# Sixteen-wide diagonal blocks of the first two groups inverted by substitution on VectorE instead of by four join levels

## The diff under test

For the two groups of n = 0 the 16x16 diagonal blocks of both heads (64 blocks) are stored from LT to HBM in 16 transfers, read back with one block on two partitions, solved together in 15 columns of two VectorE operations each, stored, and loaded in 16 transfers onto the diagonal of XT. Levels 0 to 3 go, levels 4 to 6 stay. The preparation that stood between levels 1 to 3 is moved: on TensorE ahead of level 4, on VectorE around the solve, on ScalarE's weight scaling behind level 4. GpSimd makes only the masks of levels 4 to 6 and clears XT.

```diff
+EARLY = 4
+W0 = 1 << EARLY
+BLOCKS0 = 2 * TILES * P // W0
+SHARE0 = P // BLOCKS0
+COLS0 = W0 // SHARE0
 LN_EPS = 1e-5
...
+        Z0 = cmp1[:, :, :, :].rearrange("p t a b -> p (t a b)").rearrange("p (j i) -> p j i", j=W0)
+        halves = [cmp2[:, :, :, :].rearrange("p t a b -> p (t a b)")[:, COLS0 * W0 * i:COLS0 * W0 * (i + 1)].rearrange(
+            "p (c i) -> p c i", c=COLS0) for i in range(2)]
+        Y0, Y0t = halves
+        unit0 = R[0][:, 0, 0:COLS0 * W0].rearrange("p (c i) -> p c i", c=COLS0)
+        lt0_hbm = nc.dram_tensor("lt0_blocks", [BLOCKS0, W0 * W0], F32, kind="Internal").ap()
+        x0_hbm = nc.dram_tensor("x0_blocks", [BLOCKS0, W0 * W0], F32, kind="Internal").ap()
+        id0_hbm = nc.dram_tensor("id0_block", [W0, W0], F32, kind="Internal").ap()
+        lt_hbm = nc.dram_tensor("lt_blocks", [BLOCKS, W * W], F32, kind="Internal").ap()
+        x_hbm = nc.dram_tensor("x_blocks", [BLOCKS, W * W], F32, kind="Internal").ap()
+        id_hbm = nc.dram_tensor("id_block", [W, W], F32, kind="Internal").ap()
         gate = [sb(f"gate{h}", [P, TILES, E]) for h in range(H)]
...
         def level(n, k):
 
-            return k if type(n) is int and n == 0 else LEVELS - 1 + (LEVELS - 1 - SOLVED + 1) * (n - 1) + k - SOLVED + 1
+            return k - EARLY + 1 if type(n) is int and n == 0 else LEVELS - EARLY + (LEVELS - SOLVED) * (n - 1) + k - SOLVED + 1
 
         def solved_one(n):
 
-            return SOLVED + n
+            return SOLVED - EARLY + 1 + n
 
         col = lambda t, n, h, i: t[:, bass.ds(n * B + (TILES * h + i), 1)]
...
+            sp.dma_start(id0_hbm, ident[0:W0, 0:W0]).then_inc(unit0_flat, 16)
+            sp.wait_ge(unit0_flat, 16)
+            sp.dma_start(unit0.rearrange("p c i -> p (c i)"),
+                         id0_hbm.rearrange("(q c) i -> q (c i)", q=SHARE0).unsqueeze(0).to_broadcast([BLOCKS0, SHARE0, COLS0 * W0])
+                         ).then_inc(unit0_in, 16)
+            per = P // W0
+            for h in range(H):
+                sp.wait_ge(att[h]["LT"], 1)
+                for r in range(per):
+                    sp.dma_start(lt0_hbm.rearrange("(h t r) (j i) -> h r j t i", h=H, r=per, j=W0)[h, r],
+                                 LT[h][W0 * r:W0 * r + W0, :, W0 * r:W0 * r + W0]).then_inc(lt0_flat, 16)
+            sp.wait_ge(lt0_flat, 16 * H * per)
+            sp.dma_start(Z0.rearrange("p j i -> p (j i)"),
+                         lt0_hbm.unsqueeze(1).to_broadcast([BLOCKS0, SHARE0, W0 * W0])).then_inc(z0_in, 16)
+            sp.wait_ge(solved0, 1)
+            sp.dma_start(x0_hbm.rearrange("b (q f) -> (b q) f", q=SHARE0), Y0.rearrange("p c i -> p (c i)")).then_inc(x0_flat, 16)
+            sp.wait_ge(x0_flat, 16)
+            sp.wait_ge(xt_zero, H)
+            for h in range(H):
+                for r in range(per):
+                    sp.dma_start(XT[h][W0 * r:W0 * r + W0, :, W0 * r:W0 * r + W0],
+                                 x0_hbm.rearrange("(h t r) (c i) -> h r c t i", h=H, r=per, c=W0)[h, r]).then_inc(xt0[h], 16)
...
             pool.affine_select(out=ge_tri[:, :, :], in_=ge_tri[:, :, :], compare_op=ALU.is_ge, fill=0.0, base=0,
                                pattern=[[1, E], [-1, E]], channel_multiplier=0)
 
-            v0 = join[:, 0, :].rearrange("p (c s) -> p c s", s=2)[:, :, 1]
-            pool.affine_select(out=v0, in_=v0, compare_op=ALU.not_equal, fill=-1.0, base=0,
-                               pattern=[[-2, P // 2]], channel_multiplier=1)
-            for k in range(1, LEVELS):
+            for k in range(EARLY, LEVELS):
                 b = 1 << k
                 v = join[:, k, :].rearrange("p (c s w) -> p c s w", s=2, w=b)[:, :, 0, :]
...
                 pool.memset(S[h][:, :, :], 0.0).then_inc(zero_done, 1)
+                pool.memset(XT[h][:, :, :], 0.0).then_inc(xt_zero, 1)
 
...
 
-            def first_level(n, h):
-
-                a = att[h]
-                pool.wait_ge(a["LT"], nth(n))
-                pool.tensor_tensor(Tn[h][:, :, :], LT[h][:, :, :],
-                                   join[:, 0, :].unsqueeze(1).to_broadcast([P, TILES, P]), ALU.mult).then_inc(a["tmp0"], 1)
-                pool.wait_ge(a["tmp0"], nth(n))
-                pool.tensor_tensor(XT[h][:, :, :], Tn[h][:, :, :],
-                                   ident[:, :].unsqueeze(1).to_broadcast([P, TILES, P]), ALU.add).then_inc(a["XT0"], 1)
-
 
             pool.wait_ge(ld_ready, 3)
             log_decays(0, 1)
-            first_level(0, 1)
...
@@ -638,42 +663,38 @@
             weight_squares(0, 0)
             att_dec(0, 1, ATT_FIRST[1])
             att_v(0, 0, ATT_FIRST[0])
-            att_x0(0, 0, ATT_FIRST[0])
             att_v(0, 1, ATT_FIRST[1])
-            att_x0(0, 1, ATT_FIRST[1])
             weight_squares(0, 1)
             weight_squares(1, 0)
-            keep_rkT(1, 0)
-            act.wait_ge(rk_made, H)
-            for k in range(1, LEVELS - 1):
+            weight_squares(1, 1)
+            for h in range(H):
+                keep_rkT(1, h)
+            for h in range(H):
+                keep_rkT(2, h)
+            for h in range(H):
+                att_x0(0, h, ATT_FIRST[h])
+            for h in range(H):
+                keep_rkT(3, h)
+            for k in range(EARLY, LEVELS - 1):
                 for h in range(H):
-                    att_xt(0, h, ATT_FIRST[h], k)
-                if k == 1:
-                    weight_squares(1, 1)
-                    keep_rkT(1, 1)
-                    keep_rkT(2, 0)
+                    att_xt(0, h, ATT_FIRST[h], k, first=True)
+                if k == 4:
                     for i in range(TILES):
                         base(0, 0, i)
-                if k == 2:
-                    keep_rkT(2, 1)
-                    keep_rkT(3, 0)
                     act.wait_ge(scale_ready, 3)
                     act.wait_ge(w_squares, 4)
                     high_1(0)
                     high_1(1)
-                if k == 3:
-                    keep_rkT(3, 1)
                     high_1(2)
                     high_2(0)
+                if k == 5:
+                    gates_exp(1)
                     high_1(3)
-                if k == 4:
-                    gates_exp(1)
                     high_2(1)
                     high_1(4)
-                    high_2(2)
-                if k == 5:
-                    decays_exp(1)
-                    high_1(5)
+            decays_exp(1)
+            high_1(5)
+            high_2(2)
             att_vnew(0, 0, ATT_FIRST[0])
             high_1(6)
             high_2(3)
...
 
-                if k <= 3:
-                    read_keys(k, part)
-                if (k, part) == (2, 0):
-                    weight_bounds()
-                if (k, part) == (2, 1):
-                    weight_scales()
-                if (k, part) == (3, 0):
+                if k == 4:
+                    read_keys(3, part)
+                if (k, part) == (4, 1):
                     weight_small()
-                if (k, part) == (4, 0):
                     lengths(1)
-                if (k, part) == (4, 1):
+                if (k, part) == (5, 0):
+                    split_low(0)
                     gates_in(1)
                 if (k, part) == (5, 1):
+                    split_low(1)
+                    split_low(2)
+                if (k, part) == (6, 0):
                     gates_out(1)
-                if (k, part) in ((4, 0), (4, 1), (5, 0), (6, 0)):
-                    split_low(2 * (k - 4) + part - (k == 6))
                 if (k, part) == (6, 1):
-                    for e in range(4, 7):
+                    for e in range(3, 7):
                         split_low(e)
 
 
             att_products(0, 0, ATT_FIRST[0])
-
-            dve.wait_ge(att[0]["LT"], 1)
-            dve.wait_ge(consts, 1)
-            dve.tensor_tensor(Tn[0][:, :, :], LT[0][:, :, :], join[:, 0, :].unsqueeze(1).to_broadcast([P, TILES, P]),
-                              ALU.mult).then_inc(att[0]["tmp0"], 1)
-            dve.wait_ge(att[0]["tmp0"], 1)
-            dve.tensor_tensor(XT[0][:, :, :], Tn[0][:, :, :], ident[:, :].unsqueeze(1).to_broadcast([P, TILES, P]),
-                              ALU.add).then_inc(att[0]["XT0"], 1)
             att_products(0, 1, ATT_FIRST[1])
             for h in range(H):
                 dve.nop().then_inc(att[h]["R"], 1)
-            for k in range(1, LEVELS):
-                att_tn(0, 0, ATT_FIRST[0], k)
-                if k == 1:
-                    norms(1)
-                att_tn(0, 1, ATT_FIRST[1], k)
+            norms(1)
+            read_keys(1, 0)
+            read_keys(1, 1)
+
+            dve.wait_ge(unit0_in, 16)
+            dve.wait_ge(z0_in, 16)
+            for j in range(W0 - 1):
+                lo = j + 1 if j else 0
+                y = Y0 if j else unit0
+                link(dve.tensor_tensor(Y0t[:, :, lo:W0], Z0[:, j, lo:W0].unsqueeze(1).to_broadcast([P, COLS0, W0 - lo]),
```

(101 more changed lines are left out.)

## The program it belongs to

```python
M = jnp.tril(-(wk_scaled @ jnp.swapaxes(wk, -1, -2)) * L_mask, -1)
A = solve_triangular(eye - M, jnp.broadcast_to(eye, M.shape), lower=True, unit_diagonal=True)
def step(S, inp):
    v_new = A_i @ vsc_i - A_i @ wkd_i @ S
    o_i = rkd_i @ S + intra_i @ v_new
    S = ced_i[..., None, None] * S + wkp_i @ v_new
    return (S, o_i)
...
h = jax.nn.relu(jnp.einsum('bth,ehf->betf', x, W1) + b1[None, :, None, :])
y = jnp.einsum('betf,efh->beth', h, W2) + b2[None, :, None, :]
return jnp.einsum('bte,beth->bth', gate, y)
```

## Baseline

| | |
|---|---|
| time before | 596.46 us, median of 3 (592.27 to 597.81) |
| the profiled execution | 596.78 us, its span 595.1 us |
| busy, share of the span | PE 86%, DVE 74%, ACT 72%, POOL 35% |
| chain that ended last, by engine | PE 36%, POOL 28%, DVE 11%, issue 10%, DMA 8%, ACT 5% |
| of it the two lines of the GpSimd solve | L441 13%, L439 12% |
| 57 to 64 us | PE busy 7.00 of 7.00 us, DVE 4.84, ACT 5.84, POOL 0.43 |
| 84 to 98 us | PE busy 4.10 of 14.00 us, DVE 10.59, ACT 6.28, POOL 9.09 |
| ScalarE's first weight scaling (L563) | at 57.60 us |
| DMA lt_blocks<-LT, 16 KB | 24 issues, 1.5 us to landing |
| DMA w2f<-lt_blocks, 512 KB | 6 issues, 4.4 us to landing |
| DMA x_blocks<-w2f, 64 KB | 6 issues, 1.5 us to landing |
| DMA w2f<-x_blocks, 16 KB | 24 issues, 1.8 us to landing |

### Its profile

One profiled execution on the slowest core, in us unless ns is written; L12 is line 12 of the kernel. 1 busy time (PEld: TensorE's weight loads), 2 busy tenths in 40 slices (PEclk: granted clock), 3 DMA queues, 4 the chain that ended last, 5 costly groups with the idle time before them and its releaser, 6 DMA issues.

```text
span 595.1 us, 14264 instructions
## 1 busy us (share of the span) xinstructions
PE 512.7 (86%) x5097; PEld 394.5 (66%) x5104; DVE 439.9 (74%) x1206; ACT 430.1 (72%) x783; POOL 206.1 (35%) x462
## 2 busy tenths in 40 slices
PE   2679855887899974999789997999899999999996
PEld 2569843665777753777567775777677776667775
DVE  6787886688677845778757776788677778786775
ACT  2376875688478852887658874987788779898994
POOL 6210236288683585038800785038500000000000
PEclk9899996899899995999989998999999999999999
DMA  7800000100100200020000100020000000000000
GB/s 203 232 1 2 1 0 6 41 2 7 44 2 15 54 1 10 2 58 2 10 5 13 50 1 10 2 59 2 10 3 19 1 2 2 19 2 2 20 2 19
DMA packets 23772, 13.93 MB, mean 23 GB/s; under 512 B 8424, under 2 KB 21904, under 8 KB 23696
## 3 DMA queue, kind: packets, MB, share of 16 engines
q1 hardware_dynamic: 23344, 12.80, 8.2%
q10 hardware_dynamic: 352, 0.15, 0.1%
HBM read 10.06 MB, written 2.89 MB: 22 GB/s over the span
## 4 chain that ended last, share of the span: by engine, by line
PE 36%; POOL 28%; DVE 11%; issue 10%; DMA 8%; ACT 5%; SPq 2%; DVEq 0%; ACTq 0%; POOLq 0%
PE bank L1398 13%; POOL w2f L441 13%; PE bank L1411 12%; POOL w2f L439 12%; DMA w2f<-lt_blocks 4%; DVE w1f L1064 3%; PE bank L1296 2%; DMA lt_blocks<-LT 2%; PE bank L1276 1%; PE bank L1182 1%; ACT w1f L618 1%; ACT w2f L614 1%; SPq L276 1%; DVE x_all L1042 1%; PE bank L1388 1%
## 5 line engine op out<-in xcount | busy, mean ns | idle before, releaser
L1064 DVE TENSOR_TENSOR w1f<-w2f,w1f 128x512 f16<-128x512 f32 x256 | 186.5, 728 | 89.9 <-ACT w1f L618 87.7
L1398 PEld LDWEIGHTS bank<-w2p,w1f 128*128 128x128 f16 x3072 | 194.4, 99 | 80.8 <-DVE x_all L1042 12.9
L614 ACT ACTIVATE w2f<-bank,b1s 128x512 f32<-128x512 f32 x256 | 177.8, 694 | 85.7 <-PE bank L1411 58.7
L1398 PE MATMUL bank<-w2p,w1f 128*128 128x128 f16 x3072 | 217.1, 222 | 12.7 <-DVE x_all L1042 12.6
L1411 PE MATMUL bank<-xp,w1p 128*128 128x512 f16 x768 | 213.5, 388 | 4.7 <-issue 2.3
L618 ACT ACTIVATE w1f<-bank,b1s 128x512 f16<-128x512 f32 x256 | 177.0, 691 | 0.6 <-PE bank L1398 0.6
L439 POOL TENSOR_TENSOR w2f<-w2f 128x128 f32<-128x128 f32 (+30 forms) x186 | 72.2, 388 | 137.8 <-DMA w2f<-lt_blocks 123.7
L1411 PEld LDWEIGHTS bank<-xp,w1p 128*128 128x128 f16 x768 | 68.1, 99 | 42.1 <-issue 7.1
L1042 DVE SCALAR_TENSOR_TENSOR x_all<-bank,gates,x_all 128x128 f32<-128x128 f32 (+1 forms) x256 | 86.9, 342 | 4.4 <-issue 2.5
L441 POOL TENSOR_TENSOR w2f<-w2f 128x128 f32<-128x128 f32 (+30 forms) x186 | 75.8, 408 | 14.6
L1276 PE MATMUL bank<-X,LT 128*128 128x128 f32 x192 | 26.5, 281 | 1.4 <-ACT X L542 1.4
(11 more groups left out here) (204 smaller groups left out, 578.9 us busy)
## 6 DMA issues: line engine op xcount, KB each, us to landing
w2f<-lt_blocks SPq DMA_DIRECT2D x6, 512.0 KB, 4.4
x_all<-in_L_attn_out_dram SPq DMA_DIRECT2D x4, 512.0 KB, 6.8
w1f<-in_L_ffn_W_dram SPq DMA_DIRECT2D x1, 2048.0 KB, 10.5
w2f<-in_L_ffn_W_dram SPq DMA_DIRECT2D x8, 256.0 KB, 7.0
out_dram<-x_all SPq DMA_DIRECT2D x8, 256.0 KB, 2.6
lt_blocks<-LT SPq DMA_DIRECT2D x24, 16.0 KB, 1.5
x_blocks<-w2f SPq DMA_DIRECT2D x6, 64.0 KB, 1.5
w2f<-x_blocks SPq DMA_DIRECT2D x24, 16.0 KB, 1.8
```

The costliest lines, as they stand in the source:

```text
L614: act.activation(hf[u % 2], bank[UP[u % 2]][:, :], ACT.Relu, bias=b1s[:, e, c:c + 1], scale=H_SCALE).then_inc(m["hf"], 1)
L1064: dve.tensor_tensor(hp[e % 2][:, 1, c, :], hf[u % 2], hp[e % 2][:, 0, c, :], ALU.subtract).then_inc(m["hlo"], 1)
L1398: ins = pe.matmul(tl(DOWN[e % 2])[:, i, :], hp[e % 2][:, a, c, i * P:(i + 1) * P], w2p[:, w, e, c, :], start=(c == 0 and j == 0), stop=(c ...
```

## A guess before measuring

A serial chain through the first groups' joins sets the time: the detour brings the second head's level 4 product near 64 us against 57 to 59, the value product 8 us late, almost whole to the end: 604 us, 596.5 to 610.

## Measured

The edit cost 3.2% of the run time.

The changed kernel takes 614.37 us (median of 4, 613.61 to 615.61) against 595.3 us of the kernel before (median of 4, 592.27 to 597.81): ratio 1.0325, 95% interval 1.0294 to 1.0356. It is 19.1 us slower. The profiled execution took 614.97 us, its span is 613.3 us.

The account below looks back on a forecast made before the run.

Parts of the forecast that it names:

- The detour: Blocks through HBM and VectorE before level 4: SBUF near 43 us, solved 51 us, second head's level 4 product near 64 us.
- I see no catching up there: Levels 4 to 6 behind the detour: lateness is not regained, value product at about 84 us, 8 us late.
- filled rather than idle: Removed levels 1 to 3: TensorE also does all turning of later keys inside them, so their 22 us are not idle.
- the delay reaches the end almost whole: After the value product: weights' low halves, second pair's keys and GpSimd solves hang on it, so its 8 us carry through.
- The strongest way to the other side: 16x16 transfers issued in 0.3 us each, later levels 5 us without filler: value product 5 us earlier, time 591 us.

## Looking back

### Why the prediction was wrong

The prediction was 604 us with a range of 596.5 to 610 us: slower, by 8 us. Measured were 614.37 us, slower by 19.1 us.

**The detour was sized right.** The first part of the forecast followed the 16x16 blocks through HBM and VectorE back to TensorE. Forecast: blocks in SBUF near 43 us, solved at 51 us, the second head's level 4 product near 64 us. Measured: 43.3 us, 51.2 us and 64.05 us. The detour is longer than what it replaces, since two times sixteen transfers are issued 0.47 us apart and four transfers are waited for one after another, where the removed levels took TensorE 22 us. Level 4 starts 3.5 us later for the first head and 5.8 us later for the second, where the forecast had 5 to 7 us. The Trainium skill, "DMA: Bandwidth & Descriptors", section "Anatomy of one DMA — SWDGE (gpsimd) path", puts the fixed part of a transfer at about 2 us, most of it the wait for the confirmation of the last write, for transfers issued from GpSimd; the small stores here, issued from SyncE, landed 1.46 us after the last issue, so they stay below that figure.

**The step that failed: "I see no catching up there", with the levels behind the detour at about their old length.** The prediction put the value product at about 84 us, 20 us behind the second head's level 4 product, where the kernel before took 17.6 us. It came at 98.28 us, 34.2 us behind. The stretch from level 4 to the value product, which the change leaves in place, grew from 18.9 to 37.8 us. This is the main cause of the 19.1 us. Some 2.3 us of the growth are the detour's, as the second head's blocks come later; the rest has two parts.

- The clock. In the kernel before, the preparation that filled the levels also kept TensorE busy, 7.00 of 7.00 us in the stretches before level 4 (43 to 50 and 50 to 57 us), at a granted clock of 1.00 (2.4 GHz). In the detour TensorE was busy 1.71 of 7 and 3.70 of 9 us, and the granted clock was 0.50 (1.2 GHz) from 43 to 69 us, and again between 0.50 and 0.83 from 86 to 100 us. Eight products of a level took 2.07 us instead of 1.06 us. With products that nobody reads in all larger gaps, and nothing else changed, the clock stayed at 1.00 to 91 us, the stretch took 30.6 us and the time was 606.36 us: 7.3 us of the stretch and 8.0 us of the time. With such products in the detour alone nothing was gained (614.83 us): the clock was at 0.50 again from 59 to 64 us, and level 4 started 2.9 us later. The Trainium skill, "TensorE: Matmul & The Clock Gate", section "Part 1: The HAM clock gate", says that the array's clock is at half rate by default and after idling, and that activity releases it. The traces of both kernels agree with it, but one run, told in the last section, had a granted clock of 0.62 while TensorE was busy 9.00 of 9 us, and there the measurement stands. The prediction had the idle time in its own words ("filled rather than idle") and drew nothing from it for the speed of what comes after.
- The order. At the full clock 30.6 us are still 11.7 us more than before, and 9.3 us more without the later blocks of the second head. In level 4 of the changed kernel the second head's Tn ends at 66.85 us, then VectorE makes the last keys until 67.9 us, and TensorE, in order, turns them before it may start the level's second product at 68.83 us, though the first head's Tn had been there since 63.2 us; at the level's end the same happens again (74.26 to 76.52 us). In level 5 VectorE stood until 83.88 us for ScalarE's first scaled weight with both additions behind it; with the splits of the weights moved behind the last level and nothing else, that shortened level 5 by 2.9 us, and the time by no more than the runs scatter. With the keys' work moved into the detour as well, level 4 to the value product took 19.4 us, and the time was 604.83 us, 9.5 us less, though level 4 then started 5.6 us later. That run also had its clock at 1.00 from 69 to 86 us, so the two gains, 8.0 and 9.5 us, overlap: with the work moved and unread products in the detour the time was 602.46 us, 11.9 us less. Set against the kernel before as measured beside each run, the three gains are 7.9, 7.9 and 10.3 us. The profile with the work moved is that of its fastest execution (600.76 us), so the 19.4 us are its best case.

The prediction had seen that the weights' scaling and the splits had moved into levels 5 and 6, and took it as a reason that nothing would be regained; it did not put a price on VectorE waiting for them, nor on the keys in level 4. At full clock level 4 was 6.7 us longer than before, 4.3 us without the second head's delay; with the keys out of it, from the second head's product to level 5 it took 4.2 us, against 5.2 us before. The prediction also misread where the scaling had stood: 57.6 us lies not inside level 3 but 0.7 us into level 4, which started at 56.91 us. In the changed kernel ScalarE's first scaling came at 83.1 us, 22.7 us after the start of level 4.

**That the delay reaches the end almost whole** held roughly: the value product was 22.5 us late, the next group's LT was 23.2 us late and the span ended 18.2 us later. (LT is the triangle that the next group's solve waits for.) In the changed kernel the stretch from that LT to the end is 484.0 us, in its six variants 483.5 to 485.4 us, in the one profile of the kernel before it is 489 us. From 153 to 201 us the changed kernel has a granted clock of 1.00 where the kernel before, in the same stage (130 to 180 us), has 0.97. Whether those 5 us are the change's or that one execution's was not tested; single executions of the kernel before lie between 590.8 and 600.3 us.

**The strongest way to the other side** was transfers issued in 0.3 us each and levels of 5 us without filler, with the value product 5 us earlier than in the kernel before. That sum does not come out: the 24 issues that the second head's path holds save 4 us at 0.17 us each and put the second head's product at 60 us, and three levels of 5 us then end at 75 us, where the value product already stood (75.82 us). The issues came 0.47 us apart, and of the variants of the changed kernel only those with the preparation moved had levels 5 and 6 at 4.7 and 5.0 us.

### What to carry to other kernels

Taking work off TensorE in the middle of a chain can lower its clock for what stays, as it did here (1.00 to 0.50): price the products behind a new idle stretch by rows at the low clock, not by the rows of the full version. When levels that carried other work are removed, follow each piece of that work to its new place and ask, on each in-order engine, what now stands behind it and whom it waits for; here that cost about 9 us, where the removed levels had taken 22 us. Count the delay of the last head or part, not of the first. And a detour over HBM of two times sixteen small transfers is paid in issue time, 7.3 us each way, however fast the solve between them is.

### What the runs showed of the hardware

- The granted clock follows the activity late, and not in the same way each time. In the run with unread products in all larger gaps it was 1.00 from 36 to 91 us. The run with the preparation moved and the same products up to 53 us had nearly the same gap of TensorE from 41.4 us on (1.30 us against 1.09 us), yet got 1.00 from 36 to 43 us, then 0.62 from 43 to 52 us with TensorE busy 9.00 of 9 us (0.50 from 45 to 51 us), where 64 added matmuls took 10.19 us instead of 7.39 us. In the changed kernel itself the clock was 0.72 from 75 to 81 us with TensorE busy all the time, and 1.00 from 81 to 86 us with TensorE busy 1.98 of 5 us.
- In the four kernels with unread products in the detour, sixteen stores took the issuing queue 8.4 us instead of 7.37 us, the loads 7.8 to 8.4 us instead of 7.33 us. In the chain of the run with all gaps filled, one of the loads took 1.48 us to issue where the others took 0.43 us:

```profile
55.72 0.43 SPq L329
...
56.19 1.48 SPq L329
...
57.71 0.43 SPq L329
```

What held it was not tested; it is 1.5 to 2.1 us that those runs carry beside what they were to show, and so the clock's part may be up to 2 us above the 8.0 us.
